# A spectrum written out ring by ring, and gathered ring by ring

## The chip, the cores and the metric

The kernel runs on one core of one Trainium2 chip. The metric is device time in microseconds (us) for one execution, from the first to the last instruction of the program, with what lies around it. Names of engines: PE is TensorE, DVE is VectorE, ACT is ScalarE, POOL is GpSimd, SP is SyncE, which only issues transfers here.

## The reference

One layer of a vision tower on 64 images of three channels, 192 planes of 518 x 518. Each plane's 2-D Fourier transform is cropped to 192 x 192 frequencies, sorted by distance from the centre into 16 bins, and made into tokens; attention and a mixture of experts follow.

```
f = fftshift(fft2(images)); power = abs(f[..., cy-96:cy+96, cx-96:cx+96])
power_sorted = power.reshape(B, C, 192*192)[:, :, sorted_radial_indices]
tokens = einsum('bnf,ef->bne', power_sorted as (B, 16, C*2304), W) + b
tokens = concat([cls, tokens]) + sinusoidal_pe          # 17 tokens of 192
h = layernorm(tokens + attention(tokens))               # 12 heads, low-rank q, k, v
out = layernorm(h + top2_of_8_experts(h))
```

## The kernel before

The program has three phases with a barrier between them: `dft_phase`, `token_attention_phase`, `expert_phase`. Only the first two are touched.

**The transform.** DFT matrices are applied by TensorE, one plane after another, in float32. Planes are loaded by SP into four buffers (`image`, line 249); VectorE folds rows (lines 370 and 374), TensorE transforms rows (line 313), ACT and VectorE fold again (433, 385), TensorE transforms columns (351), and ACT, VectorE, GpSimd and ACT again make the magnitude (441, 395 and 396, 449, 496, 457). Even and odd frequencies are computed apart (`g` in `row_transform` and `columns`), and are kept apart: each half of 98 columns has the 49 even ones first and then the 49 odd ones.

A magnitude lands in `mags` [98 rows v, half, 98 columns u, 2 signs, 48 planes]. The 192 planes are four stages of 48, and the halves of `mags` take turns. When a stage is done its half is written to the DRAM scratch `power`, which has one row of 384 values for each cell and sign order: (v, u, order) by (stage, sign, plane). SP issues that flush in seven parts of 14 columns u, three transfers each (lines 230 and 234). Stages 0 to 2 are flushed inside the next stage's loop, a part ahead of each group of four plane loads. The last stage's flush is issued after the last root (`rooted`), and SP then waits for all of it (line 281) before the barrier.

**The tokens.** `rows` is a table that says which row of `power` each pixel of each bin needs. The work is 72 tiles: eight pairs of bins, nine tiles in each, 2 x 128 rows of 384 values. GpSimd gathers a tile by two indirect transfers (line 625) into one of nine slots of `gathered`; ACT splits it by sign (`part`, line 850), TensorE multiplies it with the weights (line 652, 12 instructions a tile) and, between tiles, does the token's low-rank projections. GpSimd may run ahead until a slot is used again (`parted`). In a few places the two pixels of a double row are not of one cell. Those 4 x 128 *mixed* rows are put together first: GpSimd gathers their two sources (eight gathers), SP waits for all and stores them to the end of `power` (line 613, eight stores), GpSimd waits for the stores, and only then begins with the tiles. SP issues the small weights (line 605) ahead of these stores and the later phases' tables (615, 617) behind them.

Of the kernel before, what the change touches and what calls it, by code (L numbers as in the profile page):

```python
# [39 lines left out]
JP = JC // 2  # L40
DOUBLES = V * V * 2
MIXED = 4
EH = E // 2
# [11 lines left out]
def trig(pos):  # L55
# [5 lines left out]
    return t.reshape(-1, U).astype(np.float32)  # L61


def folded_trig():

    t = trig(FOLD).reshape(P, 4, NE)
# [4 lines left out]
def bin_doubles():  # L71


    inner = np.arange(1, BINSZ - 1).reshape(-1, 2)
    return np.concatenate([inner, [[0, BINSZ - 1]]])


def radial_rows():
# [10 lines left out]
    place = lambda f: (f % 2) * NE + f // 2  # L89
    cell, minus = place(v) * V + place(np.abs(u)), (u < 0).astype(int)  # L90
    at = np.arange(BINS)[:, None, None] * BINSZ + bin_doubles()[None]
    a, b = at[..., 0], at[..., 1]
    row = cell[a] * 2 + minus[a]
# [3 lines left out]
    first, second = np.zeros((2, MIXED * P), int)  # L97
    first[:count] = row[mixed]
    second[:count] = (cell[b] * 2 + 1 - minus[b])[mixed]
    row[mixed] = DOUBLES + np.arange(count)  # L100
    row = row.reshape(BINS // 2, 2, JP, P).transpose(3, 0, 2, 1).reshape(P, BINS * JP)
    fix = np.concatenate([a.reshape(MIXED, P).T for a in (first, second)], 1)
    return np.ascontiguousarray(np.concatenate([row, fix], 1).astype(np.int32))
# [10 lines left out]
def dft_phase(nc, d, scratch, weight, rows, ident, spare):  # L114
# [8 lines left out]
    PARTS = 7  # L123
    NU = V // PARTS
# [3 lines left out]
    assert STAGES % 2 == 0 and PARTS < STEPS - 1 and NU * PARTS == V  # L128
    with ExitStack() as ctx:
# [11 lines left out]
        mags = sb("mags", [P, 2, V, 2, STAGE])  # L141
# [5 lines left out]
        rest = mags[:].rearrange("p h u s i -> p (h u s i)")  # L147
# [35 lines left out]
        def _(sp):  # L183
# [41 lines left out]
            def flush(s, k):  # L225

                part = bass.ds((k - 1) * NU, NU)
                power = scratch["power"][0:DOUBLES].rearrange("(v u o) (g s i) -> g o v u s i", v=V, o=2,
                                                              g=STAGES, s=2)
                sp.dma_start(power[s, 0][:, part].rearrange("v u s i -> v u (s i)"),  # L230
                             mags[0:V, s % 2, part].rearrange("v u s i -> v u (s i)"))\
                    .then_inc(stage_out[s % 2], 16)
                for sign in range(2):
                    sp.dma_start(power[s, 1][:, part, sign], mags[0:V, s % 2, part, 1 - sign])\
# [5 lines left out]
            for s in range(STAGES):  # L240
# [28 lines left out]
                with sp.Fori(1, PARTS + 1) as k:  # L269
                    if s:  # L270
                        flush(s - 1, k)
                    refill(k)
                with sp.Fori(PARTS + 1, STEPS if s < STAGES - 1 else STEPS - 1) as k:
                    refill(k)
# [9 lines left out]
        def _(pe):  # L284
# [134 lines left out]
        def _(act):  # L419
# [33 lines left out]
            def root(n, j, half, at):  # L453

                one = slice(at, at + 1) if isinstance(at, int) else bass.ds(at, 1)
                dst = mags[0:V, half, :, :, one].rearrange("p u s a -> p s (u a)")
# [57 lines left out]
PAIRS = BINS // 2  # L514
SLICES = 3
SJ = JP // SLICES
# [12 lines left out]
def token_attention_phase(nc, d, scratch, weight, rows, ident, tables, h1, logits):  # L529
# [11 lines left out]
    with ExitStack() as ctx:  # L541
# [24 lines left out]
        k_heads = sb("k_heads", [EH, 2, GB, HH, S])  # L566
        low_heads = sb("low_heads", [RANK, 2, GB, HH, S])
        v_heads = sb("v_heads", [HS, 2, GB, 2, EH])
# [986 lines left out]
```

## Time and profile before

| | us |
|---|---|
| median of 3 runs (lowest to highest) | 1461.25 (1454.81 to 1462.16) |
| the profiled execution | 1457.66 |
| its span, first to last instruction | 1455.8 |
| PE busy in it | 1291.2 (89%) |
| DVE busy in it | 894.2 (61%) |
| ACT busy in it | 481.2 (33%) |
| POOL busy in it | 343.3 (24%) |

The profile is of one execution, so its numbers are read against that execution's own time. Busy shares are means over phases with different limits; what bounds a phase is read from that phase.

### The profile page before, as it was taken

What the parts mean: (1) busy time and instruction counts of PE and PEld (TensorE: products, weight loads), DVE (VectorE), ACT (ScalarE), POOL (GpSimd) and SP (SyncE); (2) the same over time, 40 slices, a digit from 0 to 9 for tenths busy, and PEclk for the clock granted to TensorE, in tenths of its full rate; (3) what the DMA queues carried; (4) which work ended last, traced back from release to release, by engine and by line L of the source; (5) the groups of instructions that cost most, each with busy time, mean ns of one, the idle gap of its engine ahead of it and who ended that gap; (6) DMA issues with size and microseconds to landing.
All of it is one profiled execution on the core that took longest, in us unless ns stands there. A gap on an engine that the chain in (4) does not pass through costs nothing. (4 is left out here: it accounts for less than half of the span.)

```text
span 1455.8 us, 53723 instructions
## 1 busy us (share of the span) xinstructions
PE 1291.2 (89%) x22275; PEld 1247.9 (86%) x22275; DVE 894.2 (61%) x1514; ACT 481.2 (33%) x1134; POOL 343.3 (24%) x384
## 2 busy tenths in 40 slices
PE   7999999999999999999999990099999799659990
PEld 6899999999999999999999990099999687459990
DVE  1589889898888989898888980001111775501115
ACT  1233434343333434343343430034433321113330
POOL 0021211212121121212121120377775000310004
PEclk9999999999999999999999995589999876559995
DMA  8677777999866999767899739765554000339962
GB/s 292 241 261 267 277 271 277 271 290 323 300 246 239 306 302 306 272 249 257 285 321 306 264 118 165 162 211 158 158 158 129 1 1 1 99 109 278 274 198 69
DMA packets 195174, 317.15 MB, mean 218 GB/s; under 512 B 136968, under 2 KB 153148, under 8 KB 170556
## 3 DMA queue, kind: packets, MB, share of 16 engines
q1 hardware_dynamic: 183740, 283.35, 60.9%
q0 software_dynamic: 11392, 33.24, 7.9%
q8 instruction: 26, 0.43, 0.1%
q14 instruction: 16, 0.13, 0.0%
HBM read 277.22 MB, written 39.32 MB: 217 GB/s over the span
## 5 line engine op out<-in xcount | busy, mean ns | idle before, releaser
L313 PE MATMUL rows<-ktab,fold_y 128*64 128x98 f32 x12288 | 556.3, 247 | 0.0
L313 PEld LDWEIGHTS rows<-ktab,fold_y 128*64 128x64 f32 x12288 | 534.7, 136 | 0.3 <-issue 0.2
L496 POOL TENSOR_TENSOR power<-token_rows 98x196 f32<-98x196 f32 x192 | 163.9, 853 | 714.1 <-ACT token_rows L449 714.1
L351 PE MATMUL cols<-ktab,fold_x 128*64 128x98 f32 (+1 forms) x6144 | 297.8, 248 | 0.8 <-issue 0.7
L351 PEld LDWEIGHTS cols<-ktab,fold_x 128*64 128x64 f32 (+1 forms) x6144 | 272.1, 124 | 13.4 <-issue 13.4
L385 DVE TENSOR_TENSOR fold_x<-rows,high 128x392 f32<-128x392 f32 x384 | 199.3, 561 | 81.5 <-PE rows L313 75.4
L370 DVE TENSOR_TENSOR fold_y<-image 128x1024 f32<-128x1024 f32 x192 | 233.2, 1215 | 22.8 <-DMA image<-in_x 22.8
L374 DVE TENSOR_TENSOR fold_y<-image 128x1024 f32<-128x1024 f32 x192 | 233.0, 1213 | 0.0
L441 ACT COPY second<-cols 98x196 f32<-98x196 f32 x192 | 61.9, 322 | 405.2 <-PE cols L351 405.2
L652 PE MATMUL bank<-weight,by_sign 128*128 128x192 f32 x864 | 162.1, 346 | 19.6 <-ACT by_sign L850 19.6
L652 PEld LDWEIGHTS bank<-weight,by_sign 128*128 128x128 f32 x864 | 156.9, 264 | 20.3 <-issue 18.2
L625 POOL DMA_INDIRECT gathered<-power,rows x152 | 143.9, 946 | 97.3 <-issue 45.1
L449 ACT ACTIVATE token_rows<-token_rows 98x392 f32<-98x392 f32 x192 | 101.9, 531 | 98.2 <-DVE token_rows L396 98.2
L850 ACT COPY by_sign<-gathered 128x384 f32<-128x384 f32 x144 | 66.5, 510 | 146.4 <-DMA gathered<-power,rows 146.0
L457 ACT ACTIVATE mags<-power 98x196 f32 (+1 forms) x192 | 108.6, 565 | 1.3 <-POOL power L496 1.3
L433 ACT COPY high<-rows 128x392 f32<-128x392 f32 x192 | 90.1, 469 | 3.3 <-PE rows L313 3.3
L395 DVE TENSOR_TENSOR token_rows<-cols,second 98x196 f32<-98x196 f32 x192 | 68.3, 356 | 30.5 <-ACT second L441 30.5
L1321 ACT ACTIVATE hidden<-ebank,b_fc 128x128 f32<-128x128 f32 x144 | 42.3, 365 | 119.0 <-PE ebank L1273 119.0
L1273 PE MATMUL ebank<-features,w_fc 96*128 96x128 f32 x576 | 73.5, 288 | 1.2 <-DVE features L1416 1.2
L1273 PEld LDWEIGHTS ebank<-features,w_fc 96*128 96x128 f32 x576 | 72.2, 203 | 1.8 <-issue 1.8
L396 DVE TENSOR_TENSOR token_rows<-cols,second 98x196 f32<-98x196 f32 x192 | 67.2, 350 | 0.0
L1416 DVE COPY features<-ebank 96x256 f32<-96x256 f32 x24 | 10.1, 421 | 91.4 <-PE ebank L1260 91.4
(148 smaller groups left out, 779.2 us busy)
## 6 DMA issues: line engine op xcount, KB each, us to landing
image<-in_x SPq DMA_DIRECT2D x192, 1024.0 KB, 5.7
power<-mags SPq DMA_DIRECT2D x28, 514.5 KB
power<-mags SPq DMA_DIRECT2D x56, 257.2 KB
w_fc<-in_w_fc SPq DMA_DIRECT2D x24, 576.0 KB, 4.3
w_proj<-in_w_proj SPq DMA_DIRECT2D x24, 576.0 KB, 5.9
weight<-in_tok_w SPq DMA_DIRECT2D x12, 432.0 KB, 5.4
low<-left_cols SPq DMA_DIRECT2D x192, 4.6 KB
low<-left_rows SPq DMA_DIRECT2D x192, 4.6 KB
```

Source lines behind the costliest of these rows:

```text
L313: mm = nc.tensor.matmul(parity(rows_ps[i][h][m:m + MH, j * U:(j + 1) * U], g), fold_y[:, i, 2 * g + a, q * P + m:q * P + m + MH], ktab[:, ...
L351: mm = nc.tensor.matmul(parity(cols_ps[slot][m:high, t * U:(t + 1) * U], g), fold_x[:, i, 2 * g + a, t * V + m:t * V + high], ktab[:, 2 * ...
L370: nc.vector.tensor_tensor(fold_y[:, i, 0:2], image[:, s, 0:2], image[:, s, 2:4], ALU.add)
L374: nc.vector.tensor_tensor(fold_y[:, i, 2:4], image[:, s, 0:2], image[:, s, 2:4], ALU.subtract)\
L385: ins = nc.vector.tensor_tensor(fold_x[:, i, 2 * k:2 * k + 2].rearrange("p a u -> p (a u)"), a, b, op)
L433: nc.scalar.copy(high[:, i], rows_ps[i][1][:, 0:2 * U]).then_inc(high_copied, 1)
L449: nc.scalar.activation(squares[:, i].rearrange("p w u -> p (w u)"), parts[:, i].rearrange("p w u -> p (w u)"), ACT.Square)\
L457: nc.scalar.activation(dst, power2[:, j % 2].rearrange("p (s u) -> p s u", s=2), ACT.Sqrt)\
L496: ins = nc.gpsimd.tensor_tensor(power2[:, i].rearrange("p (w v) -> p w v", w=2), squares[:, i, :, 0:V], squares[:, i, ::-1, V:U], ALU.add)
L625: nc.gpsimd.indirect_dma_start(gathered[:, slot // 2, slot % 2], None, source, bass.IndirectOffsetOnAxis(ap=rows[:, column:column + 1], ax ...
L652: mm = nc.tensor.matmul(acc, by_channel[:, k, c], weight[:, 2 * j + k, c], start=j == 0 and k == 0 and c == 0, stop=j == JP - 1 and k == 1 ...
L1273: mm = nc.tensor.matmul(o, w_fc[:, i, h, f * P:(f + 1) * P], features[:, q, h], start=h == 0, stop=h == 1)
```

## The change

Frequencies are kept in natural order: the tables of cosines put even and odd side by side again (`trig`), and the two matmuls for even and odd write every other column. The spectrum is cut into four rings by the larger of v and u, with bounds 0, 42, 70, 84, 98. A ring is one square block or two blocks (`flush_blocks`), each written to a stretch of `power` of its own, ring after ring, with the mixed rows' stretches between them (`power_layout`). All flushes go by these seven blocks of different sizes, in place of seven equal parts. The last stage's half of `mags` becomes a tensor of its own, `last_mags`, that lives on into the token phase, and its flush moves across the barrier: it is the first thing that SP issues there, ring 0, then the weights, then rings 1 to 3. GpSimd waits for a ring, or for a set of mixed rows, only ahead of the first gather that needs it. Mixed rows are gathered in four sets into buffers of their own (`fix`), each but the first five tiles (`LEAD`) ahead of its need; ACT stores sets 0 and 1, SP sets 2 and 3. By the table of rows, tiles 0 to 7 need ring 0 and set 0, tile 8 the first to need ring 1 and set 1, tile 26 rings 2 and 3 and set 2, tile 52 set 3.

```diff
+RINGS = [0, 42, 70, 84, V]
+FIX_RING = [0, 1, 3, 3]
+def flush_blocks():
+    blocks = []
+    for ring, (lo, hi) in enumerate(zip(RINGS, RINGS[1:])):
+        blocks.append((ring, slice(lo, hi), slice(0, hi)))
+        if lo:
+            blocks.append((ring, slice(0, lo), slice(lo, hi)))
+    return blocks
+def trig(pos):
+    return parity_trig(pos).reshape(-1, 2, 2, NE).transpose(0, 1, 3, 2).reshape(-1, U)
...
-        mags = sb("mags", [P, 2, V, 2, STAGE])
+        mags = [sb("mags", [P, V, 2, STAGE]), last_mags]
...
+            def flush(s, start, vs, us):
+                power = power_block(scratch["power"], start, vs, us)
+                sp.dma_start(power[s, 0].rearrange("v u s i -> v u (s i)"),
+                             mags[s % 2][vs, us].rearrange("v u s i -> v u (s i)")).then_inc(stage_out[s % 2], 16)
                 for sign in range(2):
+                    sp.dma_start(power[s, 1][:, :, sign], mags[s % 2][vs, us, 1 - sign])\
                         .then_inc(stage_out[s % 2], 16)
...
-            sp.wait_ge(rooted, IMAGES)
-            for k in range(PARTS):
-                flush(STAGES - 1, k + 1)
             for i in range(2):
-                sp.wait_ge(stage_out[i], 16 * FLUSH * (STAGES // 2))
+                sp.wait_ge(stage_out[i], 16 * FLUSH * (STAGES // 2 - i))
...
             def parity(a, g):
-                return a.rearrange("p (t g f) -> p t g f", t=2, g=2)[:, :, g]
+                return a.rearrange("p (t f g) -> p t f g", t=2, g=2)[:, :, :, g]
...
+            flush(0)
             for dst, src in loads:
                 sp.dma_start(dst[:], d[src]).then_inc(weights_in, 16)
-            sp.wait_ge(mixed_in, 16 * 2 * MIXED)
...
+            for r in range(1, len(RINGS) - 1):
+                flush(r)
+            for f in range(2, MIXED):
+                store_mixed(sp, f)
...
-            for f in range(2 * MIXED):
-                gather(f, BINS * JP + f, mixed_in, scratch["power"][0:DOUBLES])
-            pool.wait_ge(mixed_out, 16 * 2 * MIXED)
...
+            ahead = {tile_fix.index(f + 1): f for f in range(MIXED)}
+            known = gather_mixed(0, 0)
+            for n in range(PAIRS * JP):
+                p, j = divmod(n, JP)
+                if n + LEAD in ahead and ahead[n + LEAD]:
+                    known = gather_mixed(ahead[n + LEAD], known)
+                known = wait_rows(known, tile_end[n])
+                if p and j % SJ == 0:
+                    pool.wait_ge(parted, n - JP + SJ)
+                for m in range(2):
+                    gather(gathered[:, j, m], 2 * n + m, chunk_in[j], scratch["power"][0:tile_end[n]])
...
+            store_mixed(act, 0)
             for p in range(PAIRS):
                 for j in range(JP):
                     part(p, j)
+                    if p == 0 and j == LEAD - 1:
+                        store_mixed(act, 1)
```

How instructions stand now. On TensorE, in the loop of the transform, a matmul's output before (partitions x runs x run length), first for rows and then for columns:

```order
L313 MATMUL rows<-ktab,fold_y 64x2x49 x64
L328 MATMUL cols<-low 98x196 x8
L351 MATMUL cols<-ktab,fold_x 64x2x49
L351 MATMUL cols<-ktab,fold_x 34x2x49
L351 MATMUL cols<-ktab,fold_x 64x2x49
```

and after the change, where the 98 values are one run with a constant step of two values:

```order
L364 MATMUL rows<-ktab,fold_y 64x98 x64
L379 MATMUL cols<-low 98x196 x8
L402 MATMUL cols<-ktab,fold_x 64x98
L402 MATMUL cols<-ktab,fold_x 34x98
L402 MATMUL cols<-ktab,fold_x 64x98
```

The number of instructions and their order are the same; only where a column goes is new.

On SP, around the barrier between the two phases, before (rows of the barrier are branches; what an instruction waits for stands in brackets):

```order
L234 DMA power<-mags 98x14x48 x2
L230 DMA power<-mags 98x14x96
L234 DMA power<-mags 98x14x48 x2
L129 UNCONDITIONAL_BRANCH [waits preloaded,stage_out1,stage_out0]
L602 UNCONDITIONAL_BRANCH [waits barrier_Pool_Activation_PE_DVE_SP_release]
L605 DMA code<-in_code 96x34
```

and after the change:

```order
L187 UNCONDITIONAL_BRANCH [waits preloaded,stage_out1,stage_out0]
L671 UNCONDITIONAL_BRANCH [waits barrier_Pool_Activation_PE_DVE_SP_release]
L679 DMA power<-last_mags 1764x1x96
L682 DMA power<-last_mags 1764x1x48 x2
L686 DMA code<-in_code 96x34
```

The whole flush has moved from ahead of the barrier to behind it, ring 0 (1764 cells) ahead of the weights and rings 1 to 3 behind them.

On POOL, from the barrier on, before (`gathered` is the destination, eight mixed gathers first):

```order
L622 UNCONDITIONAL_BRANCH [waits barrier_Pool_Activation_PE_DVE_SP_gather]
L625 DMA gathered<-power,rows 128x384 x8
L625 DMA gathered<-power,rows 128x384 [waits mixed_out]
L625 DMA gathered<-power,rows 128x384 x17
L625 DMA gathered<-power,rows 128x384 [waits parted]
```

and after the change (a gather into `k_heads` is one of mixed rows, whose buffer shares that tensor's room):

```order
L699 UNCONDITIONAL_BRANCH [waits barrier_Pool_Activation_PE_DVE_SP_gather]
L702 DMA k_heads<-power,rows 128x384 [waits ring_out0]
L702 DMA k_heads<-power,rows 128x384
L702 DMA gathered<-power,rows 128x384 [waits mixed_out0]
L702 DMA gathered<-power,rows 128x384 x5
L702 DMA k_heads<-power,rows 128x384 [waits ring_out1]
L702 DMA k_heads<-power,rows 128x384
L702 DMA gathered<-power,rows 128x384 x10
L702 DMA gathered<-power,rows 128x384 [waits mixed_out1]
```

Two mixed gathers stand ahead of the first tile instead of eight. The wait for ring 1 comes ahead of tile 3, with the second mixed set; the one for rings 2 and 3 comes the same way ahead of tile 21, with the third.

## Rows read from the trace of the kernel before

**Rows 1.** The page: busy tenths in 40 equal slices, and granted clock.

```profile
PE   7999999999999999999999990099999799659990
...
PEclk9999999999999999999999995589999876559995
```

**Rows 2.** Windows in the transform: busy us (instructions), clock, DMA share, GB/s.

```profile
core 0: us, PE busy (x) PEld busy (x) DVE busy (x) ACT busy (x) POOL busy (x), PEclk, DMA share, GB/s
...
330.00:360.00 30.00, 30.00 (x707) 29.62 (x704) 26.54 (x43) 11.82 (x28) 6.01 (x7) 1.00 0.98 318
...
410.00:480.00 70.00, 70.00 (x1630) 68.49 (x1627) 62.50 (x98) 27.13 (x65) 14.45 (x17) 1.00 0.73 243
```

**Rows 3.** Groups in the transform: busy us, mean ns, idle time ahead.

```profile
L370 DVE TENSOR_TENSOR fold_y<-image 128x1024 f32<-128x1024 f32 x176 | 213.8, 1215 | 0.0
```

**Rows 4.** Timeline of the hand-over: start us, duration, engine, line, what.

```profile
878.38 0.53 ACT L457 ACTIVATE mags<-power 98x196 f32<-98x196 f32 x1 [0.64 <-POOL power L496]
878.93 0.37 SPq L230 DMA_DIRECT2D power<-mags  x1
...
883.00 1.33 SPq L230 DMA_DIRECT2D power<-mags  x1
...
909.03 1.66 SPq L230 DMA_DIRECT2D power<-mags  x1
910.73 3.66 SPq L234 DMA_DIRECT2D power<-mags  x2
918.72 0.34 SPq L605 DMA_DIRECT2D code<-in_code  x1
...
919.50 1.10 POOL L625 DMA_INDIRECT gathered<-power,rows  x1 [41.16 <-POOLq L129]
...
923.79 0.33 SPq L605 DMA_DIRECT2D row_feat<-in_row_feat  x1
...
928.41 0.95 POOL L625 DMA_INDIRECT gathered<-power,rows  x1 [0.30 <-issue]
931.93 5.41 SPq L613 DMA_DIRECT2D power<-gathered  x8
...
939.83 0.94 POOL L625 DMA_INDIRECT gathered<-power,rows  x1 [10.47 <-DMA power<-gathered]
...
946.05 4.18 PE L652 MATMUL bank<-weight,by_sign 128*128 128x192 f32 x12 [17.98 <-ACT by_sign L850]
```

**Rows 5.** Waits of SP's queue: us in total, times, longest.

```profile
SPq L281 <- DMA power<-mags: 3.9, 1, 3.9
```

**Rows 6.** Windows: the old flush, and the token stage's steady part (columns as above).

```profile
878.90:918.70 39.80, 0.00 (x0) 0.00 (x0) 0.00 (x0) 0.01 (x1) 0.00 (x0) 0.51 1.13 185
...
955.00:1119.50 164.50, 164.50 (x1013) 164.50 (x1012) 17.85 (x64) 66.20 (x150) 124.59 (x132) 1.00 0.56 159
```

**Rows 7.** Timeline of the end of the token stage.

```profile
1118.59 0.95 POOL L625 DMA_INDIRECT gathered<-power,rows  x1 [0.30 <-issue]
...
1121.63 0.93 ACT L850 COPY by_sign<-gathered 128x384 f32<-128x384 f32 x2 [1.47 <-DMA gathered<-power,rows]
...
1125.72 2.32 PE L652 MATMUL bank<-weight,by_sign 128*128 128x192 f32 x12
```

**Rows 8.** Source line 625, the gathers: ns and us, min/median/max.

```profile
L625 POOL DMA_INDIRECT gathered<-power,rows x152: 942/946/1100, 919.5 to 1118.6; - x152
...
DMA to landing us min/median/max: 2.9/3.1/7.7
```

**Rows 9.** SP in stage 1: one part's flush, and the plane loads' landing.

```profile
282.25 0.36 SPq L230 DMA_DIRECT2D power<-mags  x1
282.84 5.22 SPq L234 DMA_DIRECT2D power<-mags  x2
...
DMA to landing us min/median/max: 4.7/5.7/10.4
```

More of the change, by code:

```diff
@@ L75, in bin_doubles, with power_layout, power_block @@
     return np.concatenate([inner, [[0, BINSZ - 1]]])
+def flush_blocks():
[5 more added lines that the diff above has]
+    return blocks
+def power_layout():
+    blocks, base, ring_end, fix_base, at = flush_blocks(), [], [], [], 0
+    for ring in range(len(RINGS) - 1):
+        for r, vs, us in blocks:
+            if r == ring:
+                base.append(at)
+                at += 2 * (vs.stop - vs.start) * (us.stop - us.start)
+        ring_end.append(at)
+        for f in range(MIXED):
+            if FIX_RING[f] == ring:
+                fix_base.append(at)
+                at += P
+    return base, ring_end, fix_base
+def power_block(power, start, vs, us):
+    rows = 2 * (vs.stop - vs.start) * (us.stop - us.start)
+    return power[start:start + rows].rearrange("(v u o) (g s i) -> g o v u s i", v=vs.stop - vs.start, o=2,
+                                               g=IMAGES // STAGE, s=2)
 def radial_rows():
@@ L96, in radial_rows @@
     assert count <= MIXED * P
-    first, second = np.zeros((2, MIXED * P), int)
+    first, second, far = np.zeros((3, MIXED * P), int)
     first[:count] = row[mixed]
-    second[:count] = (cell[b] * 2 + 1 - minus[b])[mixed]
-    row[mixed] = DOUBLES + np.arange(count)
-    row = row.reshape(BINS // 2, 2, JP, P).transpose(3, 0, 2, 1).reshape(P, BINS * JP)
+    second[:count] = (cell[b] + 1 - minus[b])[mixed]
+    far[:count] = np.maximum(ring[a], ring[b])[mixed]
+    tile_ring = ring[at].reshape(PAIRS * JP, -1).max(1)
+    tile_fix = (np.cumsum(mixed.reshape(PAIRS * JP, -1).sum(1)) + P - 1) // P
+    assert (far.reshape(MIXED, P).max(1) <= FIX_RING).all()
+    row[mixed] = (np.asarray(fix_base)[:, None] + np.arange(P)).reshape(-1)[:count]
+    ends = np.stack([np.asarray(ring_end)[tile_ring], np.asarray(fix_base)[tile_fix - 1] + P])
+    row = row.transpose(2, 0, 1).reshape(P, BINS * JP)
     fix = np.concatenate([a.reshape(MIXED, P).T for a in (first, second)], 1)
-    return np.ascontiguousarray(np.concatenate([row, fix], 1).astype(np.int32))
+    table = np.ascontiguousarray(np.concatenate([row, fix], 1).astype(np.int32))
+    whole = lambda a: [int(i) for i in a]
+    return table, whole(tile_fix), whole(ends.max(0))
 def position_code():
@@ L526, in head_masks, with token_attention_phase @@
     return of_head, feat_feat, row_feat
-def token_attention_phase(nc, d, scratch, weight, rows, ident, tables, h1, logits):
+def token_attention_phase(nc, d, scratch, weight, rows, ident, tables, last_mags, h1, logits):
     with ExitStack() as ctx:
@@ L1516, in layout @@
         "ktab": folded_trig(), "full": np.ascontiguousarray(tab), "left": trig(LEFT),
-        "rows": radial_rows(), "code": position_code(),
+        "rows": radial_rows()[0], "code": position_code(),
         "tok_w": np.ascontiguousarray(
```

124 lines of the change are left out of this document (74 added, 50 removed).

## The prediction

> **What bounds the kernel now.** I read the page's busy tenths first. TensorE is at nine tenths through the transform, at zero in two slices, and at nine tenths again in the token stage; the granted clock falls to half at the hole [rows 1]. The question is therefore what each of the three stretches waits for.
>
> In the transform TensorE is busy for all of every window, with or without a flush in it: 707 instructions in 30 us of stage 1's flush (23.6 per us), 1630 in 70 us after it (23.3 per us) [rows 2]. With 100 instructions an image (64 of the row transform, 32 of the columns, 4 as its share of the leftovers) that is 4.29 us an image. VectorE is busy for 62.5 of the 70 us and never sat idle ahead of the line that reads an image [rows 2, 3]. So the transform is bound by TensorE, the flushes of stages 0 to 2 cost it nothing, and a slower matmul would be paid in full.
>
> The hole goes from the last root (878.38 + 0.53 = 878.91) to the first matmul of the token stage at 946.05: 67 us [rows 4]. Three things fill it one after another. The flush takes 878.93 to 914.39 to issue and lands 3.9 us later, at 918.3 [rows 4, 5]; in that time no compute engine works and the transfers' share is 1.13, at 185 GB/s [rows 6]. Then come eight gathers of mixed rows from 919.50, eight stores of them from 931.93, and at 939.83 the first gather of a tile [rows 4].
>
> In the token stage GpSimd issues one gather per 1.25 us: the first at 939.83, the 144th at 1118.59, so (1118.59 - 939.83)/143 = 1.250 us with no break [rows 4, 7]. Each issue takes 0.946 us [rows 8]. TensorE is busy all the while too [rows 6]; it goes from 946.05 to 1125.72 + 2.32 = 1128.04, or 182.0 us, against 178.8 us of gathers [rows 4, 7]. The two are nearly level, and both simply start late. What counts is how early the first tile's gather can go, and what is added to GpSimd's 1.25 us steps.
>
> **The change, part by part.** Times below are on the profiled execution's axis; its span is 1455.8 us and its time 1457.66, so 1.9 us lie around the span. The median of the runs shown is 1461.25, 3.6 above it.
>
> *Start of the flush.* The old flush landed at 918.3 and the next phase's first transfer went at 918.72 [rows 4, 5], so the barrier costs 0.4 us. The new first ring waits for the same barrier after the last root: 879.3 instead of 878.93.
>
> *Ring 0.* In the old flush five parts of 98 x 14 = 1372 cells took 909.03 - 883.00 = 26.03 us, or 3.79 ns a cell [rows 4]. All 9604 cells would take 36.4 us at that pace, and the flush took 39.4 until landed, so 3.0 us is fixed. Ring 0 has 42 x 42 = 1764 cells: 6.7 + 3.0 us, landed at 889.0. The block reads 42 partitions where the old parts read 98; no row shows that pace. If it were half, 6.7 us more. I take the old pace, since the bytes, the run lengths and the queue are the old ones.
>
> *Mixed rows.* Only two of the eight gathers stand ahead of the first tile now. The old last one was issued at 928.41 and its store at 931.93, 3.52 us later; eight stores took 5.41 us to issue (0.68 each) and the tile's gather followed 2.5 us after them [rows 4]. New: gathers at 889.0 and 890.25, stores from 893.8 to 895.1, first tile's gather at 897.6. ACT issues these stores; it has nothing else to do then. But ring 1 is on its way at that time. A gather's landing is 3.1 us at the median and 7.7 at most [rows 8]; 4.6 us more on each of the two hops gives 906.8, and with a half-paced ring 0 it is 913.5. I take **900**, near the lower end, because the first gather meets an almost empty queue: SP issues eleven small loads (918.72 to 924.12 in the old run, 5.4 us) between rings 0 and 1 [rows 4].
>
> *GpSimd's steps.* 144 gathers of tiles and the six mixed ones that are now spread among them: 150 x 1.25, so the last ends 187.2 us after the first. That adds 7.5 us against before.
>
> *New waits on GpSimd.* Behind each of them all later gathers stand. (1) Ring 1, ahead of tile 3: SP gets to it by 886.0 + 5.4 = 891; 3136 cells take 11.9 + 3.0, landed at 906 alone, at 918 at half pace. GpSimd arrives at 900 + 7.5 = 907.5: nothing, or 10 us. (2) The second set of mixed rows, ahead of tile 8. From tile 4's last gather: 3.1 landing, 0.9 the copies, 1.35 the stores, 2.5 their landing, 7.9 us in all; until tile 8 GpSimd has 7 steps, 8.75 us. Nothing, or 3.7 us if that landing is the 7.7 one. (3) Rings 2 and 3, ahead of tile 21: 4704 cells, 17.8 us after ring 1, at 924 alone and 954 if everything went at half pace; GpSimd arrives at 955. Nothing. (4) The third and fourth mixed sets have five tiles, 12.5 us, each. Sum 0 to 14; I take 2.
>
> *Tail.* From the end of the last gather (1119.54) to the last multiply's end it was 8.5 us, 3.2 of them TensorE's arrears: the copies were done at 1121.63 + 0.93 = 1122.56 and TensorE began the tile at 1125.72 [rows 7]. The mixed gathers leave TensorE room to catch up, so 5.3 to 8.5; I take 6.
>
> *Sum.* 900 + 187.2 + 2 + 6 = 1095.2 against 1128.0: 32.8 us less. Best, 897.6 + 187.2 + 0 + 5.3 = 1090.1, 37.9 less; worst, 913.5 + 187.2 + 14 + 8.5 = 1123.2, 4.8 less. The phases behind it are untouched; their tables and the zeroing of the slots now load behind the fourth mixed set, near 1030, and are wanted after 1095.
>
> *Flushes inside the transform.* The seven equal parts become blocks of 980 to 1960 cells. In stage 1 one old part held SP from 282.25 to 282.84 + 5.22 = 288.06, 5.8 us [rows 9]; 1960 cells make 8.3, which issues the next image 8.3 - 4.3 = 4.0 us late. A buffer is wanted again 4 x 4.29 - 2 x 1.215 = 14.7 us after it came free, and the longest landing is 10.4 [rows 3, 9]: 4.0 + 10.4 just fits. I take 0. With half pace in the blocks of 28 and 14 partitions (1960, 1372 and 1176 cells) the same sum gives 8.0 + 3.0 + 1.4 us a stage, 37 us over three stages: the upper end.
>
> *Natural order of frequencies.* Each transform matmul now writes its 98 columns with a gap of one between them, where it wrote two runs of 49. No row of before shows a gapped output. The nearest: 64 + 32 + 4 instructions in 4.29 us is 43 ns an instruction of 98 columns, which is 0.88 ns a column if the two halves of the partitions, that the code addresses in turn, run side by side; the token matmuls write one run of 192 columns, 12 instructions in 2.32 us, 1.01 ns a column [rows 2, 7]. Short runs are no dearer than long ones, so the output order does not set the pace there, and I take 0. The dearest matmuls of the trace, at half the granted clock (1.2 GHz), take 4.18/12 = 0.35 us or 1.81 ns a column [rows 4], about double; so the upper bound is a doubled transform, 192 images x 4.29 = +824 us. The Trainium skill speaks against the change here: its page PSUM — Partial Sum Buffer, section Specifications (TRN2), gives PSUM lines of 8 bytes and says that any non-contiguous access pattern slows matmuls significantly. By that page each gapped column, which has a line of its own, would be dearer and the sum would come out above before; no run here shows it yet.
>
> **The rivals.**
> *A. Gapped columns slow the transform* (ends on the other side). For it: TensorE has no slack there [rows 2]. Against it: runs of 49 cost no more than runs of 192. It decides early: 32.8/192 = 0.17 us an image, 4% of 4.29, cancels the whole gain. At the doubled pace 1425 + 824 = 2249. (It is what the Trainium skill's PSUM page, named above, would have.)
> *B. The gathers crawl behind the rings.* For it: the flush alone has the transfers' share at 1.13 and the gathers alone at 0.56 [rows 6], so for 30 us together they want more than there is. Against it: GpSimd only waits where a ring or a mixed set is late. All terms at their worst: 1457.7 - 4.8 = 1453; halfway, 1438.
> *C. Uneven blocks hold back the images* in stages 1 to 3: 1425 + 37 = 1462.
> *D. The gain isn't there*, because TensorE is the bound of the token stage. It starts 6.2 us after the first gather, at 906, and 182.0 us later it is 1088, still ahead of 1095; it would have to lose 7 us more to its lower clock. No chance of its own; B's span covers it.
>
> **How the numbers follow.** My sum gives 1457.66 - 32.8 = 1424.9 against the profiled execution and 1428.5 against the median; I forecast 1427, between them. Chances: the forecast (1416 to 1437) 0.64, B 0.14, C 0.07, A 0.15. The low end is the best sum on the profiled axis, 1420, less the spread of the runs. The high end, 1449, takes in most of B and leaves out A, C and B's last part, about 2 in 10. The forecast's own range is 1416 to 1437. Faster by more than 0.5% (about what a measurement of this kernel can tell from no change) is below 1454: the forecast, most of B, a little of C, 0.78. Within 0.5%: the rest of B and C, 0.07. Slower: A, 0.15.
>
> **What would show it.** Right: a first tile's gather 18 to 22 us after the last root (61 before), gathers 1.25 us apart with breaks only ahead of tiles 3, 8 and 21, the last multiply near 1095, and 23.3 matmul instructions per us in the transform as before. A shows as fewer of them per us and a later last root; B as breaks longer than 2 us and landings over 7.7 us; C as idle time of VectorE ahead of the reading of an image. The prediction is wrong if the last root moves by more than a few us, or if one break on GpSimd exceeds 10 us.

## The result, and the profile after

The changed kernel takes 1475.77 us (median of 5 runs, 1474.78 to 1490.69) against 1458.63 for the kernel before in the same comparison (5 runs, 1454.81 to 1462.16): a ratio of 1.014, 95% interval 1.0087 to 1.0194. It is slower by 17 us where 34 us less were forecast, and outside the range.

The profiled execution of the changed kernel is the slowest of its five, 1490.69 us; 10.5 of its 33 us over the profiled execution of before lie behind the last multiply of the token stage (338.3 us there against 327.8). The run with cells in another order, further down, has nearly the same transform and hand-over and 322.9 us behind that multiply. So that last stretch differs between executions, and I read the two stretches ahead of it.

*The transform.* The waits of VectorE and TensorE in the profile after, us in total, times, longest; before, VectorE's wait for an image was 22.8 us in 2 times over the whole run, both at its start:

```profile
DVE fold_y L421 <- DMA image<-in_x: 57.6, 14, 20.6
PE rows L364 <- DVE fold_y L425: 21.6, 9, 3.5
```

Twelve new waits for an image have come, four in each of three stages, and TensorE waits for VectorE behind nine of them. Windows of the same kernel, with the columns of [rows 2]:

```profile
300.00:330.00 30.00, 27.97 (x616) 27.40 (x613) 23.78 (x38) 10.09 (x24) 5.20 (x6) 0.94 0.94 325
330.00:360.00 30.00, 28.65 (x662) 27.70 (x659) 25.29 (x41) 10.98 (x27) 5.13 (x6) 1.00 0.88 285
360.00:390.00 30.00, 26.77 (x592) 26.20 (x589) 22.81 (x36) 10.13 (x24) 5.21 (x6) 0.94 0.80 236
410.00:480.00 70.00, 70.00 (x1629) 68.49 (x1626) 62.79 (x97) 27.08 (x64) 13.78 (x16) 1.00 0.71 246
```

While a stage is flushed TensorE gets through 592 to 662 instructions in 30 us, where it did 707 [rows 2]. Behind the flush it does 1629 in 70 us, as before the change (1630). The gapped outputs cost nothing, then, and the loss lies in the flush. How long a block keeps SP's queue, from the start of its first transfer to the end of its third, I call its hold; the images behind it wait that long to be issued. Timeline of SP's queue in stage 1, four of its seven blocks (line 286 issues the first transfer of a block, line 289 the other two):

```profile
283.85 0.85 SPq L286 DMA_DIRECT2D power<-mags  x1
284.75 11.40 SPq L289 DMA_DIRECT2D power<-mags  x2
...
303.78 0.85 SPq L286 DMA_DIRECT2D power<-mags  x1
304.68 8.86 SPq L289 DMA_DIRECT2D power<-mags  x2
...
320.98 0.85 SPq L286 DMA_DIRECT2D power<-mags  x1
321.88 9.73 SPq L289 DMA_DIRECT2D power<-mags  x2
...
357.05 0.86 SPq L286 DMA_DIRECT2D power<-mags  x1
357.95 11.21 SPq L289 DMA_DIRECT2D power<-mags  x2
```

The block of 28 x 70 holds the queue 12.3 us, that of 42 x 28 9.8, that of 14 x 84 10.6 and that of 14 x 98 12.1, with 1372 cells like an old part. One old part held it 5.8 us [rows 9], but that is among the shortest: over the three stages the old parts held it 5.7 to 9.0 us. The longest, in the kernel before:

```profile
696.32 0.36 SPq L230 DMA_DIRECT2D power<-mags  x1
696.91 8.39 SPq L234 DMA_DIRECT2D power<-mags  x2
```

VectorE's timeline in stage 1 after the change has the waits:

```profile
284.65 1.23 DVE L421 TENSOR_TENSOR fold_y<-image 128x1024 f32<-128x1024 f32 x1 [0.87 <-DMA image<-in_x]
304.37 1.23 DVE L421 TENSOR_TENSOR fold_y<-image 128x1024 f32<-128x1024 f32 x1 [3.33 <-DMA image<-in_x]
342.08 1.22 DVE L421 TENSOR_TENSOR fold_y<-image 128x1024 f32<-128x1024 f32 x1 [2.65 <-DMA image<-in_x]
380.03 1.23 DVE L421 TENSOR_TENSOR fold_y<-image 128x1024 f32<-128x1024 f32 x1 [4.53 <-DMA image<-in_x]
```

The three long ones follow the three longest holds. The four make 11.4 us, those of all three stages 34.8 (57.6 less the 22.8 of before), and the last root is 34.1 us later (912.98 for 878.91 [rows 4]). On TensorE the loss has two parts. One is its own waits, 21.6 us. The other comes behind them: in six of the nine cases its next 64 instructions take 4.4 to 4.6 us in place of 2.9. The first case in stage 1, and the next 64 of the same kind:

```profile
307.40 4.57 PE L364 MATMUL rows<-ktab,fold_y 128*64 128x98 f32 x64 [2.03 <-DVE fold_y L425]
...
313.15 2.88 PE L364 MATMUL rows<-ktab,fold_y 128*64 128x98 f32 x64
```

The granted clock from 307.4 to 312.0 is 0.63, so TensorE ran in part at the lower of its two levels (1.2 GHz); it is 1.00 in the 5 us behind. That makes 9.6 us over the three stages, 31 with the waits; the other 3 us I can't place.

*The hand-over.* The timelines of ACT, SP, GpSimd and TensorE after, from the last root to the last multiply:

```profile
912.45 0.53 ACT L508 ACTIVATE last_mags<-power 98x196 f32<-98x196 f32 x1 [0.64 <-POOL power L547]
913.26 0.88 SPq L679 DMA_DIRECT2D power<-last_mags  x1
914.18 8.72 SPq L682 DMA_DIRECT2D power<-last_mags  x2
922.95 2.85 SPq L686 DMA_DIRECT2D code<-in_code  x1
...
927.07 1.10 POOL L702 DMA_INDIRECT k_heads<-power,rows  x1 [14.65 <-DMA power<-last_mags]
...
940.34 0.94 POOL L702 DMA_INDIRECT gathered<-power,rows  x1 [10.92 <-DMA power<-k_heads]
...
954.40 0.94 POOL L702 DMA_INDIRECT k_heads<-power,rows  x1 [6.87 <-DMA power<-last_mags]
...
974.45 0.94 POOL L702 DMA_INDIRECT gathered<-power,rows  x1 [5.35 <-DMA power<-k_heads]
...
1138.34 0.95 POOL L702 DMA_INDIRECT gathered<-power,rows  x1 [0.30 <-issue]
...
1141.83 0.93 ACT L943 COPY by_sign<-gathered 128x384 f32<-128x384 f32 x2 [1.18 <-DMA gathered<-power,rows]
...
1148.26 2.32 PE L745 MATMUL bank<-weight,by_sign 128*128 128x192 f32 x12
```

The first tile's gather goes 27.4 us after the last root (60.9 before), the last multiply ends 237.6 us after it (249.1 before). So the new hand-over gives 11.5 us, and the transform takes 34.1. That leaves 22.6, where the medians differ by 17; the stretch behind, which spans 322.9 to 338.3 us in the executions named above, can cover the rest.

### The profile page after: what moved, and what is told of

Same layout as the page of the kernel before. It is cut to its first block and busy times, and to the rows that moved or that the text cites. A ratio compares the mean times of both kernels' runs of the same rounds, so it can differ in the third digit from the quotient of the medians.

```text
span 1488.9 us, 53005 instructions
## 1 busy us (share of the span) xinstructions
PE 1325.8 (89%) x22275; PEld 1278.0 (86%) x22275; DVE 894.9 (60%) x1514; ACT 481.2 (32%) x1134; POOL 343.5 (23%) x384
## 5 line engine op out<-in xcount | busy, mean ns | idle before, releaser
L364 PE MATMUL rows<-ktab,fold_y 128*64 128x98 f32 x12288 | 565.3, 249 | 21.6 <-DVE fold_y L425 21.6
L364 PEld LDWEIGHTS rows<-ktab,fold_y 128*64 128x64 f32 x12288 | 543.1, 138 | 23.6 <-issue 23.6
L421 DVE TENSOR_TENSOR fold_y<-image 128x1024 f32<-128x1024 f32 x192 | 233.4, 1215 | 57.6 <-DMA image<-in_x 57.6
L745 PE MATMUL bank<-weight,by_sign 128*128 128x192 f32 x864 | 166.6, 351 | 30.4 <-ACT by_sign L943 30.4
L745 PEld LDWEIGHTS bank<-weight,by_sign 128*128 128x128 f32 x864 | 160.0, 266 | 32.3 <-ACT by_sign L943 18.1
L702 POOL DMA_INDIRECT gathered<-power,rows x144 | 136.3, 946 | 59.5 <-issue 42.7
L1512 DVE COPY features<-ebank 96x256 f32<-96x256 f32 x24 | 10.1, 420 | 85.8 <-PE ebank L1356 85.8
L508 ACT ACTIVATE last_mags<-power 98x196 f32 (+1 forms) x96 | 54.1, 564 | 4.2 <-POOL power L547 4.2
```

The costliest lines, as they stand in the source:

```text
L364: mm = nc.tensor.matmul(parity(rows_ps[i][h][m:m + MH, j * U:(j + 1) * U], g), fold_y[:, i, 2 * g + a, q * P + m:q * P + m + MH], ktab[:, ...
L421: nc.vector.tensor_tensor(fold_y[:, i, 0:2], image[:, s, 0:2], image[:, s, 2:4], ALU.add)
L702: nc.gpsimd.indirect_dma_start(dst, None, source, bass.IndirectOffsetOnAxis(ap=rows[:, column:column + 1], axis=0)).then_inc(signal, 16)
L745: mm = nc.tensor.matmul(acc, by_channel[:, k, c], weight[:, 2 * j + k, c], start=j == 0 and k == 0 and c == 0, stop=j == JP - 1 and k == 1 ...
```

## The experiments

Theory P, formed from the holds above: the pace of a flush transfer falls when it reads few, neighbouring partitions, and the blocks read 14 to 84 of them where the parts read 98. Rivals: S, the merged shape of the new transfers is dear to issue (the first transfer of a block takes 0.85 us, 0.36 before); G, the gapped outputs have a part in it after all. Ratios are to the kernel before on the same chip.

**Natural order alone.** The kernel before, with the changed `parity`, `parity_trig`, `trig` and `folded_trig`, and the parts as they were.

```diff
-    place = lambda f: (f % 2) * NE + f // 2
+    place = lambda f: f
...
-                return a.rearrange("p (t g f) -> p t g f", t=2, g=2)[:, :, g]
+                return a.rearrange("p (t f g) -> p t f g", t=2, g=2)[:, :, :, g]
```

> The kernel before with frequencies in natural order alone: gapped matmul outputs, seven equal flush parts, everything else as before. Theory G (gapped columns cost time in the transform) expects more than 1465 us and fewer than 23.2 matmul instructions per us away from a flush. Theories P (a flush is paced by how many partitions it reads) and S (a flush whose rows merge into one run on the DRAM side is dear to issue) expect no change: 1455 to 1462 us and 23.3 per us.

Measured: 1457.4 us (12 runs), ratio 0.9993, interval 0.9956 to 1.003. Its windows, flush and no flush:

```profile
330.00:360.00 30.00, 30.00 (x707) 29.62 (x704) 26.58 (x42) 12.17 (x30) 6.01 (x7) 1.00 0.98 288
410.00:480.00 70.00, 70.00 (x1630) 68.49 (x1627) 62.73 (x98) 27.09 (x64) 13.95 (x17) 1.00 0.72 241
```

They have the instructions of [rows 2], 707 and 1630. G falls.

**Each part in a stretch of its own.** The kernel before, seven parts of 98 x 14 as they were, but each written to one merged stretch of DRAM, the shape that the blocks have.

```diff
-                power = scratch["power"][0:DOUBLES].rearrange("(v u o) (g s i) -> g o v u s i", v=V, o=2,
-                                                              g=STAGES, s=2)
-                sp.dma_start(power[s, 0][:, part].rearrange("v u s i -> v u (s i)"),
+                strip = scratch["power"][bass.ds((k - 1) * (V * NU * 2), V * NU * 2)]
+                power = strip.rearrange("(v u o) (g s i) -> g o v u s i", v=V, o=2, g=STAGES, s=2)
+                sp.dma_start(power[s, 0].rearrange("v u s i -> v u (s i)"),
```

> The kernel before, with each of the seven equal parts given a stretch of power of its own, so that the DRAM side of a flush is one run of 1372 rows while 98 partitions are still read. Theory P expects no change (1455 to 1462 us; a part holds SP for 5.5 to 6.5 us inside the transform). Theory S expects the first transfer of a part to issue in 0.85 us instead of 0.36, a part to hold SP for 9 us or more, VectorE to wait for images, and 1468 to 1490 us.

Measured: 1457.87 us (12 runs), ratio 1.0012, interval 0.9983 to 1.004; VectorE's image waits are 23.6 us in 2 times, as before. SP's timeline:

```profile
282.87 0.99 SPq L231 DMA_DIRECT2D power<-mags  x1
284.11 7.04 SPq L235 DMA_DIRECT2D power<-mags  x2
```

The merged shape makes the first issue 0.6 us longer, and that is all: the parts hold SP 5.7 to 8.5 us over the three stages, where those of the kernel before held it 5.7 to 9.0, and the last flush takes 40.5 us (39.8 [rows 4]). S explains neither the hold nor the loss. P's 5.5 to 6.5 us for a hold was wrong as well, since it was drawn from the one part of [rows 9].

**Fourteen neighbouring rows.** The kernel before with its seven parts cut the other way: 14 rows v over all 98 u, so that each part has the 1372 cells and the runs of the old one and reads 14 partitions in place of 98. (SP's loop over the parts is written out here and in the two runs with spread rows, as it is in the changed kernel.)

```diff
-                part = bass.ds((k - 1) * NU, NU)
+                rows = slice((k - 1) * NU, k * NU)
...
-                             mags[0:V, s % 2, part].rearrange("v u s i -> v u (s i)"))\
+                             mags[rows, s % 2].rearrange("v u s i -> v u (s i)"))\
```

> The kernel before, with a flush part of 14 rows v by 98 columns u in place of 98 by 14: the same 1372 cells, but read from 14 partitions (and merged into one run on the DRAM side). Theory P expects a part to hold SP for 11 us or more and the last flush to take 60 to 90 us in place of 39, so 1490 to 1560 us. Theory S alone expects what it expects of the equal parts with stretches of their own, 1468 to 1490 us, and the same hold.

Measured: 1619.92 us (6 runs), ratio 1.1107, interval 1.1068 to 1.1147. Its SP timeline, one part in stage 1, and the first transfer of the last flush with the next phase's first one:

```profile
287.29 0.85 SPq L230 DMA_DIRECT2D power<-mags  x1
288.19 12.90 SPq L234 DMA_DIRECT2D power<-mags  x2
...
995.74 0.88 SPq L230 DMA_DIRECT2D power<-mags  x1
...
1088.23 0.35 SPq L605 DMA_DIRECT2D code<-in_code  x1
```

A part holds SP 13.8 us (10.3 to 14.2 over the three stages), and the last root comes at 995.71, 116.8 us later than before. The last flush takes 92.5 us where it took 39.8 [rows 4], with nothing beside it: over the whole of it the transfers move 80 GB/s, against 185 in [rows 6]. P stands, but it had the size too low: 60 to 90 us for the last flush and 1490 to 1560 us in all.

**Cells in the other order.** The changed kernel, with the cells of each block in DRAM u by u, so that the first transfer no longer merges.

```diff
-    return power[start:start + rows].rearrange("(v u o) (g s i) -> g o v u s i", v=vs.stop - vs.start, o=2,
+    return power[start:start + rows].rearrange("(u v o) (g s i) -> g o v u s i", v=vs.stop - vs.start, o=2,
...
-        cell[inside] = start + 2 * ((v - vs.start) * (us.stop - us.start) + u - us.start)[inside]
+        cell[inside] = start + 2 * ((u - us.start) * (vs.stop - vs.start) + v - vs.start)[inside]
```

> The changed kernel with each block's rows in power in the order (u, v) in place of (v, u), so that the DRAM side no longer merges into one run; blocks, sizes, partitions and waits are as in the changed kernel. Theory P expects 1470 to 1480 us as in the changed kernel, and blocks of 14 partitions to hold SP for 10 us or more. Theory S expects holds back to 4.2 ns a cell (8.3 us for 1960 cells, 5 for 1176), few waits for images, and 1440 to 1455 us.

Measured: 1472.62 us (6 runs), ratio 1.0109, interval 1.007 to 1.0148. The first transfer of a block takes 0.41 us again (28 x 70: 283.97 0.41, then 284.43 11.72), and the block holds SP 12.2 us all the same; image waits 61.1 us in 14 times. S falls for good: the dearer first issue was not what cost the time.

**Strips in place of squares.** The changed kernel, with each ring cut into strips of 14 u over all 98 rows.

```diff
-        blocks.append((ring, slice(lo, hi), slice(0, hi)))
-        if lo:
-            blocks.append((ring, slice(0, lo), slice(lo, hi)))
+        for u in range(lo, hi, 14):
+            blocks.append((ring, slice(0, V), slice(u, u + 14)))
...
-    ring = np.searchsorted(RINGS, np.maximum(v, u), side="right") - 1
+    ring = np.searchsorted(RINGS, u, side="right") - 1
```

> The changed kernel with every ring cut into strips of 14 frequencies u over all 98 partitions (three strips in ring 0, two in ring 1, one in each of rings 2 and 3: seven equal blocks of 1372 cells) in place of squares and their sides. Theory P (a flush transfer's pace falls with the partitions it reads): SP is held 6 to 8 us per block, no wait for an image over 25 us in all, the last root is back at 879 (+-2); ring 0 is 4116 cells, 15.6 + 3.0 us, landed near 898, the first tile's gather 12 to 14 us later at 910 to 912, the last multiply between 1100 (gathers without breaks) and 1118 (breaks as in the changed kernel); time 1430 to 1448, ratio to before 0.980 to 0.993. Rival U (the transform is late because the unrolled flush with its many blocks and the ring layout are late in themselves, whatever the partitions): last root stays near 912, time 1468 or more.

Measured: 1438.06 us (6 runs), ratio 0.9864, interval 0.9821 to 0.9906: faster than both kernels. Image waits 22.0 us in 2 times, last root 878.34; the strips hold SP 5.5 to 9.5 us (6 to 8 expected). So rival U falls. Its SP and GpSimd timelines in the hand-over, and the last multiply:

```profile
878.62 0.88 SPq L678 DMA_DIRECT2D power<-last_mags  x1
...
889.83 3.44 SPq L681 DMA_DIRECT2D power<-last_mags  x2
893.31 1.60 SPq L685 DMA_DIRECT2D code<-in_code  x1
...
897.53 1.10 POOL L701 DMA_INDIRECT k_heads<-power,rows  x1 [19.75 <-DMA power<-last_mags]
...
909.87 0.94 POOL L701 DMA_INDIRECT gathered<-power,rows  x1 [9.98 <-DMA power<-k_heads]
...
935.63 0.94 POOL L701 DMA_INDIRECT gathered<-power,rows  x1 [3.58 <-DMA power<-k_heads]
...
1107.40 2.32 PE L744 MATMUL bank<-weight,by_sign 128*128 128x192 f32 x12
```

Ring 0 has 4116 cells now in place of 1764, and SP is through with it 14.6 us after its start (878.62 to 893.27, 3.56 ns a cell); the square of 1764 cells took 9.6 (913.26 to 922.90, 5.47 ns a cell). GpSimd breaks once, for 3.6 us. The last multiply ends 231.4 us after the last root: 17.7 less than before.

**The same strips, but GpSimd waits for all rings first.**

```diff
+            for r in range(len(RINGS) - 1):
+                pool.wait_ge(ring_out[r], flushed[r])
             known = gather_mixed(0, 0)
```

> The same strips, but GpSimd waits for all four rings before its first gather; only the two-of-eight mixed gathers ahead of the first tile remain of the new hand-over. If following the rings is worth something: all strips land near 920 (39 us after the last root, as before), the first tile's gather near 932 to 934, no breaks for rings behind it, last multiply 1120 to 1126, time 1450 to 1456; against the strips kernel 8 to 22 us more. If the gathers crawl behind the rings so that they gain nothing from starting early (rival B at full size): the last multiply at the same place as in the strips kernel, within 3 us.

Measured: 1461.83 us (12 runs), ratio 1.0018, interval 0.9984 to 1.0052; 23.8 us more than the strips on the same chip. It expected 8 to 22 us more and 1450 to 1456. The first tile's gather goes at 936.96, 54.3 us after the last root (60.9 before), and the last multiply ends 252.5 us after it (249.1 before). Against before, the first tile's gather gains 6.6 us, the six mixed gathers that now stand among the others cost 7.5, and the end behind the last gather takes 2.5 more. So the gain hangs on the gathers following ring by ring; without that the new hand-over is 3.4 us longer than the old one. The comparison is a little hard on it: SP still issues the small weights between ring 0 and ring 1, 6.6 us that all gathers wait for here.

**Fourteen rows, spread.** The run with 14 neighbouring rows, with every seventh row in a part instead.

```diff
-                rows = slice((k - 1) * NU, k * NU)
+                rows = slice(k - 1, V, PARTS)
```

> The kernel before, with each part of the flush taking 14 rows v over all 98 u, as in the run with 14 neighbouring rows (1619.9 us), but every seventh row, so that the 14 partitions lie spread over the 98. The cells, the runs of 192 and 384 bytes and the number of partitions are those of that run. If the number of partitions sets the pace: as there, SP held 12 to 14 us per part, last flush some 90 us, time 1600 to 1640. If it matters which partitions are read together (neighbours share a way out): SP held 6 to 8 us per part, last flush 39 to 45 us, time 1455 to 1470. In between: both have a part.

Measured: 1464.5 us (12 runs), ratio 1.0055, interval 1.0023 to 1.0086. The last flush takes 46.3 us from its first transfer to the next phase's, 159 GB/s over the whole of it; a part holds SP 6.1 to 9.9 us. Both are a little above what the theory of neighbours expected (39 to 45 and 6 to 8). The last root is at 878.47, as before. The number of partitions is that of the run with 92.5 us. So P has to be put otherwise: what costs is that the partitions are neighbours; what is left for their being few is 6.5 us of the 52.7.

**Spread in SBUF alone.** As the run before, but the 14 rows of a part lie one behind the other in DRAM, as in the slow run.

```diff
-    cell, minus = place(v) * V + place(np.abs(u)), (u < 0).astype(int)
+    cell, minus = (place(v) % 7 * 14 + place(v) // 7) * V + place(np.abs(u)), (u < 0).astype(int)
...
+                rows, at = slice(k - 1, V, PARTS), slice((k - 1) * NU, k * NU)
-                sp.dma_start(power[s, 0][rows].rearrange("v u s i -> v u (s i)"),
+                sp.dma_start(power[s, 0][at].rearrange("v u s i -> v u (s i)"),
```

> The run with every seventh row (1464.5 us) differed from that with 14 neighbouring rows (1619.9 us) on both sides of the transfer: its 14 rows were spread in SBUF and in DRAM. Here they are spread in SBUF alone, and lie in DRAM one behind the other as in the slow run (row v stands at place v % 7 * 14 + v // 7). If the SBUF side sets the pace: SP held 8 to 10 us per part in stage 1, last flush 43 to 48 us, time 1458 to 1472. If the DRAM side does: 13 to 14 us per part, 85 to 95 us, time 1600 to 1640.

Measured: 1464.34 us (12 runs), ratio 1.0072, interval 1.003 to 1.0113. Its SP timeline, start of the last flush and of the next phase:

```profile
878.84 0.88 SPq L230 DMA_DIRECT2D power<-mags  x1
...
925.23 0.35 SPq L605 DMA_DIRECT2D code<-in_code  x1
```

46.4 us, at 159 GB/s: the side that counts is SBUF.

**The long blocks cut in two.** The changed kernel with its squares, but three blocks, the longest holds, are halved along u. Every block reads the partitions that it read, and a whole flush has the same cells.

```diff
+    for at in (5, 3, 1):
+        ring, vs, us = blocks[at]
+        mid = (us.start + us.stop) // 2
+        blocks[at:at + 1] = [(ring, vs, slice(us.start, mid)), (ring, vs, slice(mid, us.stop))]
     return blocks
```

> The changed kernel with its three longest blocks cut in two along u (28x70, 14x84 and 14x98 into two of 28x35, 14x42 and 14x49): ten blocks, one ahead of each of ten refills of the images, in place of seven. The cells, the partitions of each block and so the time of a whole flush stay. Theory H (a block's single hold of SP's queue issues the next images late; the strips were held 9.3 us without a wait): the holds left over that are 42x42, 42x28 and 84x14 with 9.5 to 10.3 us; the images' waits fall from 57.6 us in all to 25 to 35, the last root comes at 882 to 892 in place of 913, the hand-over stays as in the changed kernel (some 238 us from the last root to the last multiply), time 1450 to 1458, ratio to before 0.995 to 1.003. Rival T (the transfers of a slow flush as a whole take the engines from the images): last root over 905, time 1470 or more.

Measured: 1441.6 us (12 runs), ratio 0.9891, interval 0.9849 to 0.9933; the last root is back at 880.83. Its waits for an image:

```profile
DVE fold_y L426 <- DMA image<-in_x: 22.9, 2, 20.7
```

and one of its windows, with the columns of [rows 2]:

```profile
330.00:360.00 30.00, 30.00 (x699) 29.27 (x696) 26.74 (x43) 11.55 (x28) 5.65 (x8) 1.00 0.88 288
```

The loss is gone, more wholly than H expected (a last root at 882 to 892, 1450 to 1458 us): the holds that are left, 10.1 us at most, make no image late. Its SP timeline in stage 1 has a half of 28 x 35 (9.4 us) and one of 14 x 42 (4.0 us):

```profile
283.75 0.85 SPq L290 DMA_DIRECT2D power<-mags  x1
284.64 8.56 SPq L293 DMA_DIRECT2D power<-mags  x2
...
335.11 0.85 SPq L290 DMA_DIRECT2D power<-mags  x1
336.00 3.10 SPq L293 DMA_DIRECT2D power<-mags  x2
```

So T falls as it was put: a flush of the same slow cells costs the images nothing here. What the cut changed is not the single hold alone, though. There are ten blocks now, one ahead of each of ten refills in place of seven, so the slow transfers also lie further apart, and the blocks that were not cut hold SP a shorter time too: in stage 1 that of 42 x 28 7.2 us (9.8 in the changed kernel), that of 70 x 14 5.7 (8.9), that of 84 x 14 6.7 (10.3). Shorter holds and greater distance weren't tried apart. The hand-over is that of the changed kernel, 236.0 us.

## Why the prediction was wrong

**The step that failed: "Flushes inside the transform … I take 0".** The prediction gave the blocks the pace of the old parts and put the half pace at the upper end, as rival C, with 0.07. The sign that it named for C, idle time of VectorE ahead of the reading of an image, is what the profile shows, and so is its sign of being wrong, a last root moved by more than a few us. Its sum for C came near, 37 us over three stages against 34.1, but by luck: it had 8.0, 3.0 and 1.4 us a stage behind the blocks of 28 x 70, 14 x 98 and 14 x 84, where stage 1 has 3.3, 4.5 and 2.7, and it had no term for the half clock behind TensorE's waits. Its rule for when an image comes late held as a bound: a hold of up to some 8.6 us fits, by its numbers (4.3 us an image and 14.7 - 10.4); the changed kernel shows waits of 2.3 us and more behind the holds of those three blocks (10.5 to 13.6 us), and at most 0.9 behind the others (10.3 at most). What was wrong is the pace. It reasoned that bytes, run lengths and queue are the old ones, and those don't set it: 1372 cells held SP 5.5 to 9.5 us from 98 partitions and 10.3 to 14.2 from 14 neighbours. No row of before had a transfer from few partitions; the choice of the end of that bound was a guess, and the chance of 0.07 took it for knowledge.

**The row it took the pace from was a short one.** The prediction scaled the 5.8 us of one old part to 8.3 for 1960 cells. The longest old part, 9.0 us, scales to 12.8, and by the prediction's own rule that is late: 8.5 + 10.4 us against 14.7. So for the block of 28 x 70 the trace of before already spoke against 0 without any slow neighbours, and its 12.3 to 13.6 us don't show how much of its hold is the neighbours and how much its size. The blocks of 14 are the clear case: they have no more cells than an old part.

**The pace, shown.** With 1372 cells a part, the last flush takes 39.8 us (98 partitions; 40.5 with the merged shape), 46.3 and 46.4 (14 spread ones, two orders in DRAM) and 92.5 (14 neighbours). The Trainium skill, page SBUF — State Buffer, section Door 1: The DMA port swizzle, says that a transfer's bandwidth depends on how many of SBUF's 16 ports its partitions reach, that four partitions in a row share a port, and that the one 32 further on is again on the same port. By its map rows 0 to 13 reach 4 ports and every seventh row from 0 reaches 12. The traces agree in direction (80 and 159 GB/s). They don't in size for the square: by the map 42 rows reach 8 ports, for which the page has 189 to 196 GB/s at 1 MiB, and the trace has 103 in the 9.6 us of ring 0, whose transfers are smaller (0.3 to 0.7 MB). That ports are the cause was argued from the map; shown is only that neighbours in SBUF are slow. One thing more can be read: the transfers' mean share of the 16 engines is 0.54 over the 92.5 us and 1.13 over the 39.8, which is about the same work in sum (50 and 45 us of all 16). So the work of the engines was about the same, and about half as much of it went on at a time; whether fewer engines worked or all with pauses isn't shown.

**Point by point.**
- *Start of the flush:* 0.28 us from the last root to the first issue, 0.4 forecast. Right.
- *Ring 0:* landed and seen by GpSimd 14.1 us after the last root, 10.1 forecast. The square reads 42 neighbours; 9.6 us of holding in place of 6.7, the same wrong pace, and 4.2 us from there to the gather in place of 3.0.
- *Mixed rows:* 13.3 us from the first mixed gather to the first tile's, 11.0 forecast (900 - 889.0). The stores went 3.5 us after the gathers, as before; the tile's gather came 5.8 us behind them (2.5 before), while ring 1's transfers, issued from 930.89, were on their way, as the prediction feared. Inside its bounds.
- *GpSimd's steps:* 150 of 1.25 us. Right.
- *New waits, "I take 2":* 11.6 us beyond the usual 0.3, at tile 3 (6.87) and tile 8 (5.35), none at tile 21. The places are those forecast, the size is near the upper end of 14, since ring 1 was slow too (its two blocks held SP 9.4 and 9.0 us) and began late (the eleven small loads took 7.9 us behind ring 0, 5.4 before; all of the difference is in the first, 2.85 us for 0.34, issued right behind ring 0's transfers).
- *Tail, "I take 6":* 11.3 us, outside its bounds. The copies were done at 1142.76 and TensorE began the last tile at 1148.26: 5.5 us of arrears (3.2 before). They are not from the start, for TensorE had caught up: it waits for copies at 988, and last for the tile at 1094.48; from there to the last multiply it doesn't stop. TensorE and SP:

```profile
988.38 4.53 PE L745 MATMUL bank<-weight,by_sign 128*128 128x192 f32 x24 [1.93 <-ACT by_sign L943]
...
1085.46 0.43 SPq L694 DMA_DIRECT2D slot_rows_dram<-zero  x1
...
1094.48 3.05 PE L745 MATMUL bank<-weight,by_sign 128*128 128x192 f32 x12 [2.87 <-ACT by_sign L943]
```

SP issues the later phases' tables and the zeroing of the slots (2.3 MB) at 1081 to 1086, in the middle of the gathers (937 to 942 before, ahead of the first tile's multiply). Gathers issued from 1086 to 1092 land 6.9 to 7.7 us later (3.1 at the median of 1060 to 1080), TensorE waits 4.0 us in three times from 1082 to 1094, and its next tile takes 3.05 us in place of 2.32, at a granted clock of 0.66 from 1095 to 1100. The four other runs with the new hand-over have a wait of 2.1 to 3.1 us in the same place, 9 to 10 us behind the zeroing. The prediction named this load, near 1030, and gave it no price. No run moved it, so this is read from the traces. Rival D has a small part: once behind, TensorE is the bound and does not make it up.

- *Sum of the hand-over:* 6.3 + 9.7 + 5.3 = 21.3 us short of the forecast, 216.3 against 237.6; 11.5 of the 32.8 us are left.
- *Natural order, taken at 0:* right, 0.9993. Rival A, which held most of the chance of a slower kernel, falls: 1629 gapped instructions in 70 us against 1630 in runs of 49. The Trainium skill, page PSUM — Partial Sum Buffer, section Specifications (TRN2), would have any non-contiguous access slow matmuls significantly; this case's traces don't agree.

So the change is slower by mechanism C, and its mechanism of gain is real but about a third of the forecast: 11.5 us of hand-over against the 34.1 that the transform loses. With the long blocks cut the whole is 16.6 us faster than before (1441.6 against 1458.21), with strips 19.7 (1438.06 against 1457.72), and without following the rings not at all.

What stays open: which neighbourhood exactly is slow (14 rows on few ports without being adjacent weren't tried), why an old part holds SP anything from 5.7 to 9.0 us, and whether the images are saved by shorter holds or by slow transfers further apart.

## What to carry to other kernels

A transfer that takes the same bytes in the same runs out of fewer neighbouring partitions is another transfer: price it by a row that reads as many partitions, or cut the work along the free dimension and keep all partitions in each piece. Price it by the longest such row of the trace, not by one. What a slow transfer costs others is not set by the total: halving three of seven blocks, which made the holds shorter and put the same cells further apart, brought the last root from 912.98 back to 880.83. When two engines run level, a few us that one of them loses are not made up, so look for loads that slide into their stretch when the order of a queue changes, and count the lower clock behind a wait with the wait.

## What the runs showed of the hardware

- Over a whole flush fourteen neighbouring partitions give the stores from SBUF 80 GB/s, fourteen spread over 98 give 159, and 98 give 185, with the same runs of 192 and 384 bytes on the same queue; for the spread ones the order in DRAM changes nothing (46.3 and 46.4 us).
- The first transfer of a part takes 0.85 to 0.99 us to issue where its DRAM side is one merged stretch, and 0.36 or 0.41 in the kernel before and with cells u by u, where it is not. Merging is not all of it: every seventh row doesn't merge in DRAM and takes 0.83 us.
- Behind six of TensorE's nine waits in the transform (1.0 to 3.5 us) its next 64 instructions took 4.4 to 4.6 us in place of 2.9, with a granted clock of 0.63 in the stretch of the first.
